# Doubled maximum products, VectorE reads for the last head, a later residual sum and another order of TensorE's work

**Profile.** How to read it: one execution, slowest core, us unless ns; L and a number is a source line. 1 busy time by engine, 2 the same in 40 slices (tenths; PEclk the granted TensorE clock), 3 DMA queues, 4 the chain that set the end, 5 groups by cost and what they waited for, 6 DMA issues and landing times.

```text
span 1598.3 us, 30682 instructions
## 1 busy us (share of the span) xinstructions
PE 1346.3 (84%) x9204; PEld 630.3 (39%) x9204; DVE 1215.2 (76%) x2723; ACT 917.8 (57%) x1739; POOL 476.0 (30%) x446
## 2 busy tenths in 40 slices
PE   5656756687999999999639657999999999699998
PEld 2222222252334333433328622333333333366665
DVE  8699999867999999995372157999999995244444
ACT  4753323234688888888613342688888888622211
POOL 8569979812011111111124371011111111000000
PEclk9889889995899999999858865899999999889999
DMA  3112212113211111120173243211111110000000
GB/s 86 43 39 79 79 66 79 42 46 85 52 41 38 50 50 39 37 50 14 42 229 58 55 94 77 52 44 36 49 50 43 34 48 14 21 11 21 20 20 27
DMA packets 63687, 82.31 MB, mean 51 GB/s; under 512 B 14408, under 2 KB 48400, under 8 KB 63472
## 3 DMA queue, kind: packets, MB, share of 16 engines
q1 hardware_dynamic: 61568, 77.22, 17.3%
q0 software_dynamic: 2048, 4.20, 1.8%
HBM read 68.20 MB, written 13.17 MB: 51 GB/s over the span
## 4 chain that ended last, share of the span: by engine, by line
PE 57%; DVE 23%; ACT 12%; issue 4%; POOL 3%; DMA 1%; DVEq 0%; SPq 0%; ACTq 0%; POOLq 0%
PE psum_a L1208 16%; PE psum_a L1188 14%; ACT arena L1378 7%; DVE arena L597 7%; DVE arena L564 4%; PE psum_a L1979 4%; PE psum_b L1979 4%; DVE extra L1472 3%; PE psum_b L1176 2%; PE psum_b L1988 2%; ACT psum_a L488 2%; POOL arena L1731 2%; PE psum_a L1988 2%; DVE extra L1469 2%; PE psum_a L317 1%
## 5 line engine op out<-in xcount | busy, mean ns | idle before, releaser
L1378 ACT ACTIVATE arena<-psum_a 128x512 f32<-128x512 f32 (+1 forms) x1152 | 563.9, 592 | 75.4 <-PE psum_a L1192 37.5
L1472 DVE TENSOR_REDUCE extra<-psum_b 128x1 f32<-128x512 f32 x768 | 472.7, 683 | 12.9 <-PE psum_b L1176 6.0
L1188 PE MATMUL psum_a<-arena 59*128 59x512 bf16 (+3 forms) x1280 | 367.7, 352 | 20.7 <-ACT arena L1378 8.1
L1176 PE MATMUL psum_b<-arena 64*128 64x512 bf16 (+2 forms) x1234 | 357.5, 364 | 4.5 <-DVE extra L1472 2.3
L1208 PE MATMUL psum_a<-arena,extra 128*32 128x512 f32 (+6 forms) x3008 | 312.7, 501 | 2.3
L1469 DVE CUSTOM_DVE_ANT_0 extra<-psum_b,mask_q 128x128 bf16<-128x128 f32 (+3 forms) x512 | 221.8, 487 | 23.4 <-PE psum_b L1176 16.1
L1188 PEld LDWEIGHTS psum_a<-arena 59*128 59x128 bf16 x1280 | 104.0, 94 | 298.5 <-ACT arena L1378 269.3
L302 POOL TENSOR_TENSOR arena<-arena,extra 128x1024 f32<-128x1024 f32 x48 | 170.9, 3575 | 40.7 <-DVE arena L597 28.7
L1033 POOL TENSOR_TENSOR arena<-arena 128x512 f32<-128x512 f32 x64 | 81.7, 1276 | 258.1 <-ACT arena L1360 133.8
L1208 PEld LDWEIGHTS psum_a<-arena,extra 128*32 128x32 f32 x3008 | 89.8, 108 | 98.9 <-issue 44.7
L402 PE MATMUL psum_b<-arena,ident 128*128 128x512 f32 x192 | 101.9, 668 | 16.3 <-DVE arena L574 10.9
(11 more groups left out here) (331 smaller groups left out, 1884.2 us busy)
## 6 DMA issues: line engine op xcount, KB each, us to landing
extra<-c_rows SPq DMA_DIRECT2D x32, 512.0 KB, 3.6
arena<-q_parts SPq DMA_DIRECT2D x92, 96.0 KB
arena<-k_parts SPq DMA_DIRECT2D x92, 96.0 KB
arena<-in_L_ffn_fc_w_dram SPq DMA_DIRECT2D x32, 256.0 KB, 5.8
arena<-q_parts SPq DMA_DIRECT2D x94, 64.0 KB
arena<-k_parts SPq DMA_DIRECT2D x94, 64.0 KB
k_parts<-arena SPq DMA_DIRECT2D x40, 128.0 KB, 2.4
q_parts<-arena SPq DMA_DIRECT2D x24, 128.0 KB, 2.4
```

Source lines behind the costliest of these rows:

```text
L1176: m = e.matmul(ps[:, at:at + width], s.mq[MAX_ROWS, b, i * P:(i + 1) * P], s.mk[MAX_ROWS, b, c * CW:c * CW + width], start=True, stop=True)
L1188: m = e.matmul(score_bank(p)[:, at:at + width], s.ek[0:SCORE_ROWS + 3, b, j * P:(j + 1) * P], s.eq[0:SCORE_ROWS + 3, b, (c + 1) * CW - wid ...
L1378: m = e.activation(to, score_bank(p)[:, 0:width + more], ACT.Exp)
L1472: m = e.tensor_reduce(mpart[:, i, c:c + 1], ps[:, at:at + length], AX.X, ALU.max)
```

**Timings so far.**

| what | value |
|---|---|
| median of three runs | 1604.8 us (1601.46 to 1604.95) |
| the profiled execution, its own time | 1599.98 us |
| its span in the profile | 1598.3 us |
| PE busy | 1346.3 us (84%) |
| DVE busy | 1215.2 us (76%) |
| ACT busy | 917.8 us (57%) |
| POOL busy | 476.0 us (30%) |
| mean granted clock of TensorE | 0.914 |
| chain that ended last | PE 57%, DVE 23%, ACT 12%, issue 4%, POOL 3%, DMA 1% |

**Reference program.**

```python
def attention(x):                      # 16 heads of 8 columns, 2048 rows
    scores = einsum('bhqd,bhkd->bhqk', q, k)
    scores = where(causal, scores, neg)
    attn = softmax(scores, axis=-1)
    ctx = einsum('bhqk,bhkd->bhqd', attn, v)
    return ctx.reshape(b, s, D) @ o_w
x = x + mamba(layernorm(x))
hidden = x_norm + attention(layer_norm(x_norm))      # first layer: x_norm = layernorm(x)
x = x + (hidden + moe(layer_norm(hidden)))           # x1 + hidden2, then the experts' rows
x = x + attention1(layernorm(x))
x = x + moe1(layernorm(x))
```

**Modification.** The order of TensorE's work within a slot of a head becomes maximum pieces, scores, context, where it was scores, maximum pieces, context. The products of maximum pieces that come before the loop over heads are issued twice into the same place of the same bank; of the early ones only those whose column chunk is not the first. The last context of head 14 and the four of head 15 are no longer copied out by ScalarE: VectorE copies the first of them, and adds each of the four straight from the bank to what head 14 left, in place of GpSimd's additions for the last pair. GpSimd's addition of x1 and hidden2 moves from before the routing to behind the gathers of the third expert.

```diff
--- before.py
+++ after.py
@@ -664,13 +664,13 @@
             done = 0
             for t in range(NSC):
                 p = t + LOOK
-                if p < NSC or scores:
-                    order.append(("scores", p % NSC, p // NSC))
                 if not queue and not early:
                     order.append(("fill", 0, 0))
                 while queue and done < total * (t + 1) / (NSC if early else 3 * NSC // 5):
                     done += vector_time(queue[0])
                     order.append(queue.pop(0))
+                if p < NSC or scores:
+                    order.append(("scores", p % NSC, p // NSC))
                 if turns and t == SUM_SLOT:
                     order.append(("sum", 0, 0))
                 if turns and t == TURN_SLOT:
@@ -1052,12 +1052,12 @@
                     if kind != "last" or b == 0:
                         e.wait_ge(s.context_done, NS_H * (h + 1))
                         stage(h + 1, 1 - b)
-                if b == 1:
+                if b == 1 and kind != "last":
                     for c in range(2):
                         add(kind, pair, c)
                 if kind != "last" or b == 0:
                     split_maxima(h + 1)
-                if b == 1:
+                if b == 1 and kind != "last":
                     add(kind, pair, 2)
 
             split_maxima(0, first=True)
@@ -1070,7 +1070,6 @@
                 add("mid", i, 3)
             step("last", PAIRS - 1, 0)
             step("last", PAIRS - 1, 1)
-            add("last", PAIRS - 1, 3)
 
 
         def att_pe(e, s):
@@ -1099,7 +1098,7 @@
                     spread(early_bank(at)[:, :], k, c).then_inc(early_filled, 1)
                 else:
                     e.wait_ge(rows_made, s.L * 2 * NC + 2 * (c + 1))
-                    for i, c, width, place in MAX_PIECES[k][0]:
+                    for i, c, width, place in MAX_PIECES[k][0] * (2 if c > 0 else 1):
                         m = e.matmul(early_bank(at)[:, place:place + width], s.mq[MAX_ROWS, 0, i * P:(i + 1) * P],
                                      s.mk[MAX_ROWS, 0, c * CW:c * CW + width], start=True, stop=True)
                     m.then_inc(early_filled, 1)
@@ -1168,11 +1167,11 @@
             def ring_wait(at):
                 e.wait_ge(s.ring_freed, at - NB + 1)
 
-            def ring_piece(h, b, n, x):
+            def ring_piece(h, b, n, x, times=1):
 
                 ps, kind, k = ring(n), x[0], x[1]
                 if kind == "max":
-                    for i, c, width, at in MAX_PIECES[k][0]:
+                    for i, c, width, at in MAX_PIECES[k][0] * times:
                         m = e.matmul(ps[:, at:at + width], s.mq[MAX_ROWS, b, i * P:(i + 1) * P], s.mk[MAX_ROWS, b, c * CW:c * CW + width],
                                      start=True, stop=True)
                 else:
@@ -1192,12 +1191,15 @@
                         m = e.matmul(score_bank(p)[:, at:at + P], ident_low[:, :], mask_low[:, :], start=False, stop=True)
                 m.then_inc(s.scores_filled, 1)
 
-            def context(h, b, n):
+            def context(h, b, n, last):
 
                 c, quads = SETS[n]
                 e.wait_ge(s.exp_done, LOOK + NSC * h + SET_END[n] + 1)
                 if quads[0][0] == "diagonal":
-                    e.wait_ge(s.context_read, NC * h + c + 1)
+                    if last and c:
+                        e.wait_ge(s.add_done, NC * (PAIRS - 1) + c)
+                    else:
+                        e.wait_ge(s.context_read, NC * h + c + 1)
                 for kind, quad in quads:
                     begun = set()
                     for g, k, left, right in context_parts(c, kind):
@@ -1237,7 +1239,7 @@
                     elif what == "context":
                         if k == 0:
                             e.wait_ge(s.value_staged, h + 1)
-                        context(h, b, k)
+                        context(h, b, k, kind == "last" and b == 1)
                     else:
                         if what == "max" and ahead == 2 and k == 0:
                             e.wait_ge(s.m_loaded[b], 96 * (pair + 1 + b))
@@ -1257,7 +1259,7 @@
                 if (kind, k, ahead) == ("max", 0, 2):
                     e.wait_ge(s.m_loaded[1], 96)
                 ring_wait(AHEAD + n)
-                ring_piece(ahead - 1, ahead - 1, AHEAD + n, (kind, k))
+                ring_piece(ahead - 1, ahead - 1, AHEAD + n, (kind, k), times=2)
             e.wait_ge(s.e_loaded[0], 96)
             e.wait_ge(s.maxrow_loaded[0], 16)
             for p in range(LOOK):
@@ -1383,11 +1385,11 @@
                     exp_piece(2 * pair + b, b, p)
                     if p == SUM_SLOT + 2 and b == 0 and kind != "first":
                         copy_sum(phase(kind, 0) + RINGS[kind][0].index(("sum", 0, 0)), summed(pair, kind))
-                    if p == LOOK - 1 and b == 1:
+                    if p == LOOK - 1 and b == 1 and kind != "last":
                         read_context(kind, pair, 0, NC - 1)
                     if p == LOOK - 1 and b == 0 and kind != "first":
                         read_context("first" if kind == "second" else "mid", pair - 1, 1, NC - 1)
-                    for c in range(NC - 1):
+                    for c in range(0 if kind == "last" and b == 1 else NC - 1):
                         if p == SET_SLOT[CHUNK_SET[c]] + LOOK:
                             read_context("first" if kind == "first" else "mid", pair, b, c)
 
@@ -1398,7 +1400,6 @@
                 step("mid", i, 1)
             step("last", PAIRS - 1, 0)
             step("last", PAIRS - 1, 1)
-            read_context("last", PAIRS - 1, 1, NC - 1)
             copy_sum(LAST_SUM, LAST_SUM + 1)
 
         def att_dve(e, s):
@@ -1558,6 +1559,13 @@
                 step("mid", i, 1)
             step("last", PAIRS - 1, 0)
             step("last", PAIRS - 1, 1)
+            e.wait_ge(s.context_done, sets_done(NH - 2, CHUNK_SET[NC - 1]))
+            e.wait_ge(s.add_done, NC * (PAIRS - 1))
+            e.tensor_copy(s.oe[0][:, NC - 1, :], context_bank).then_inc(s.context_read, 1)
+            e.wait_ge(s.context_read, 1 + NC * (NH - 1))
+            for c in range(NC):
+                e.wait_ge(s.context_done, sets_done(NH - 1, CHUNK_SET[c]))
+                e.tensor_tensor(s.oe_sum[:, c, :], s.oe[0][:, c, :], context_bank, ALU.add).then_inc(s.add_done, 1)
             e.wait_ge(sum_copied, PAIRS * (s.L + 1))
             e.sem_inc(s.ring_freed, 1)
             turn_read(PAIRS - 1, LAST_SUM + 1, LAST_SUM + 1)
@@ -1708,7 +1716,6 @@
                    channel_multiplier=0).then_inc(moe_iota, 1)
             e.wait_ge(moe_iota, 4)
             e.tensor_copy(where, where_int).then_inc(moe_iota, 1)
-            e.tensor_tensor(x2, x1, hidden2, ALU.add).then_inc(x12_ready, 1)
             e.wait_ge(moe_iota, 5)
             e.wait_ge(picks_ready, 1)
             for j in range(2):
@@ -1721,6 +1728,8 @@
                 for s in range(ST):
                     e.indirect_dma_start(out=x_exp[:, x % 2, s, :], out_offset=None, in_=xt_dram,
                                          in_offset=bass.IndirectOffsetOnAxis(ap=token_int[:, s * E0 + x:s * E0 + x + 1], axis=0)).then_inc(x_exp_loaded[x % 2], 16)
+                if x == 2:
+                    e.tensor_tensor(x2, x1, hidden2, ALU.add).then_inc(x12_ready, 1)
             e.wait_ge(x12_ready, 1)
             e.wait_ge(dram_zeroed, ZEROED)
             e.wait_ge(routed, 2)
```

**Effect.** Change in run time: +1.3%.

The change makes the kernel slower: 1623.39 us, the median of four runs (1622.21 to 1628.2), against 1603.13 us for the kernel before on the same chip. The ratio is 1.0131 with a 95% interval of 1.011 to 1.0151, which is 20 to 21 us. The profiled execution took 1623.23 us.

The account below looks back on a forecast made before the run. The prediction took TensorE and VectorE both to bound the loop over heads. It summed 4 (second products) + 7.4 (last head) + 3.5 (residual sum) = 15 us less than 1604.8, predicting 1590 us, between 1580 and 1599.

Parts of the forecast that it names:

- The second products: Maximum products ahead of the heads: sending them twice raises the clock earlier, about 2 us less a layer, 4 in all.
- The stretch of first scores and contexts at half clock: Start of the heads in each layer: about 5.5 us at half clock would shrink by 2.5 us.
- eat a little: Ahead of the heads: while the clock is low a doubled piece outlasts its reduction, taking a little of the 2.5 us.
- Order of the work: Loop over heads: maximum piece ahead of the scores counts 0 us, with an error of some us over 32 heads.
- the strongest way to a slower kernel: Loop over heads: maximum piece holds back scores, ScalarE starves, 0.6 us a head, 19 us, time 1609; slower had chance 0.05.
- The last head: Last head of each layer: 2.5 us from ScalarE's reads, 1.2 us at the very end; 3.7 a layer, 7.4 in all.
- The residual sum: Addition moved behind the third expert's gather: gives back 4.2 us, may delay the fourth's gather 0.7 us; 3.5 us less.
- those three parts: Order of the work at 0 us, the last head at 7.4 us less, the residual sum at 3.5 us less.

**Why the prediction was wrong.**

I had forecast 1590 us, 15 us less; it became 20 us more. The main cause is that the second products were sent while TensorE ran at half clock.

**The second products: the step that failed.** I had counted 4 us of gain, and they cost 25 us. The step was this: the extra products would make TensorE busier, the clock would rise during the maximum search, and the first scores would run at full clock. The clock did not rise. From 400 to 420 us of the changed kernel TensorE was busy 20.00 us of 20, its 512-wide products starting every 0.427 us, and the granted clock stood at 0.50. The Trainium skill says, in "TensorE: Matmul & The Clock Gate", section "What's actually happening", that "the default state is throttled, and activity releases the throttle"; this stretch of full activity in the trace did not release it, and the measurement decides. The clock came up only after the heads had begun: with scores from 408.2 us it was at 1.00 from about 415 us before, with scores from 419.3 us from about 428 us after. In both layers of all eight kernels traced it reached 1.00 between 3.4 and 8.6 us after the first score. What in the heads' work brought it up no run separates. The stretch of first scores and contexts at half clock, which I had put at 5.5 us, was 6.6 us in the trace of the kernel before.

At that clock a 512-wide piece sent twice takes 0.853 us (VectorE's reads begin at 399.53, 400.38 and 401.24 us), while VectorE, reading pieces sent once, begins one every 0.60 us. The Trainium skill, "TensorE: Matmul & The Clock Gate", section "Wait — 56ns, not 53.3ns?", puts back-to-back products at 512 columns and the low clock at 426.7 ns; the 0.853 us for two agree. So the pace of the maximum search went from VectorE to TensorE. I had noticed that a doubled piece outlasts its reduction while the clock is low, and had let that "eat a little" of the gain, because I took the low clock to be short. It lasted through the whole search in the ring. The stage from the first ring product to the first score grew from 19.26 to 25.89 us in each layer, 13.3 us together. Measured whole, the second products cost 25 us: the full change with products sent once took 1598.17 us, with them 1623.39 us. Alone on the kernel before they made it 1.48% slower, 1625.8 us for 1602.78. Of the 25 us, the early stage, in which some maximum pieces are formed while the projections run, has 8.0 us between those two kernels (38.16 and 42.53 us for 34.56 and 38.14). The first layer's 3.6 us were measured at about the same mean clock (0.69 and 0.71). In the second layer kernels without second products took from 38.1 to 40.6 us, so only 2.0 of its 4.4 us are clear of that spread. The ring has 13.3 us, and the first pair of heads 2.2 us, nearly all in the first layer, where the clock rose 8.6 us after the first score instead of 5.1. A further 2.6 us stand behind the last turn of a pair's summed contexts (7.10 and 7.24 us for 5.87 twice). Two kernels without second products show 7.6 to 8.1 us there, and in them the clock had fallen to 0.50 by that turn, while where it took 5.87 us it fell 10 us or more later; so these 2.6 us go with the clock at that place and are not shown to be the second products'.

That the width is what counts was shown by sending second products of 128 columns instead of 512: 39 of the 56 in a layer stayed, the clock stayed at 0.50, VectorE again read every 0.60 us, and the kernel took 1599.3 us. That 512-wide second products would be free at full clock is an estimate and was not run: in the loop of the kernel before, at a granted clock of 1.00, such products start as close as 0.216 us after one another, and two of these make 0.43 us, less than 0.60.

**Order of the work: right.** I had counted nothing for the maximum piece ahead of the scores, and named its cost as the strongest way to a slower kernel, at 1609 us. With this order alone in the kernel before, the ratio was 1.0006 (0.9996 to 1.0015), 1.0 us more; a pair of heads takes 45.92 us for 45.85. The kernel was slower, but not by this way.

**The last head: right direction, the size open.** I had counted 3.7 us a layer, 2.5 of them for ScalarE's reads and 1.2 for the end of the chain. The period that ends with the last turn of a pair's summed contexts fell by 1.3 us a layer, from 39.17 to 37.87 us. That is the end of the chain, where one addition of 0.70 us replaced a read of 0.61 us and an addition of 1.27 us. The reads left ScalarE idle instead, 0.70 us ahead of the next exponentials, since TensorE was the busier engine there: from 757 to 776 us, in the last head of the kernel before, it was busy 17.44 us of 19, ScalarE 16.02 us.

```profile
757.00:776.00 19.00, 17.44 (x159) 5.83 (x155) 0.00 (x0) 16.02 (x33) 3.62 (x3) 1.00 0.00 1
```

This row of the kernel before was there to be read; I had put the 2.5 us on the wrong engine. With this part alone the whole kernel took 1597.32 us for 1603.49 (ratio 0.9944 to 0.9976), which is more than the 2.4 us seen in the periods of two layers. Its executions also had a higher mean clock, 0.913 for 0.910; the rest is not explained.

**The residual sum: mis-sized.** I had counted 4.2 us given back and 0.7 us lost. The 4.2 us came: the VectorE operation that GpSimd's addition of the residuals had held up fell from 4.88 to 0.69 us. But I had looked for the cost at the new place only in GpSimd's own queue. The addition holds VectorE up there too: an operation on 128x16 took 5.03 us beside it and 0.17 us in the kernel before, ahead of the first expert. With the sum moved alone the ratio was 1.001 (1.0001 to 1.002), no gain. The Trainium skill, "SBUF — State Buffer", section "Who interferes with whom", says that the port pair shared by VectorE and GpSimd is an exclusive lock; the traces agree in that at each place one VectorE operation lasts until GpSimd's addition is over: 850.24 to 855.27 us for the operation and 850.72 to 855.22 us for the addition after the change, 800.43 to 805.30 us and 799.75 to 804.76 us before it.

**The sum.** The whole change without the second products came out at 0.9971 (0.9958 to 0.9984), 4.6 us less; I had put those three parts at 10.9 us. So even without the failed step the gain was, by the medians, under half of what I had counted.

**What to carry to other kernels.**

Before filler work is added to raise an engine's clock, compute what it costs if the clock does not rise: here 2 x 0.427 us for each 512-wide piece against a consumer that takes one every 0.60 us, both of which the trace of the kernel before already held. If filler is sent in front of a consumer, keep product and filler together below the consumer's period at the low clock, as the 128-column ones did. When an operation of one engine lengthens an operation of another, as here, look for what the other engine does at the new place before counting a gain. And compare stages of two traces only with the granted clock of each beside them: here the early stage of the first layer took 34.4 us at a mean clock of 0.71 and 36.1 us at 0.65 in kernels that run the same work in it.

**What the runs showed that I had not expected.**

- TensorE was busy 20.00 us of 20 with back-to-back products and was granted 0.50 of its clock throughout; with products sent once, twice, or with a narrow second one, the clock stayed at 0.50 through the whole ring and rose only once scores and contexts were running.
- Products sent twice into the same place of a bank cost no visible time beyond their own: with 128-column second products VectorE's reads kept their 0.60 us.
- A VectorE operation of 0.17 us became one of 5.03 us beside GpSimd's 4.50 us addition, in two kernels alike (at 838.48 us with the sum moved alone, at 850.24 us in the whole change).
- The 5.87 us behind the last turn of a pair's summed contexts are not fixed either: the stage took 5.87 us where the clock fell 10 us or more after that turn and 7.6 to 8.1 us where it had fallen before it, in kernels with the same work there.
